# A small language-model layer: attention times V with v as the weights, in 32-column tiles

## The edit

P times V now takes the head's 32 columns of v as the weights (128 x 32) and streams the 128 columns of the transposed probabilities, so that the result comes out transposed, 32 partitions for each head, in the layout that the output projection reads. A second set of six matmuls with a 128 x 32 matrix of ones as weights gives the denominators, repeated over the 32 partitions of each head. VectorE takes the reciprocal of these 96 x 256 numbers and multiplies the 96 x 256 products, straight into oT. The two transposes of o and ScalarE's copy of oT are gone, v is stored without the columns of ones, and all steps are written out, with no loop.

```diff
@@ -25,7 +25,6 @@
 PARTS = [(k, 128, "hi") for k in range(KC)] + [(0, 128, "lo"), (1, 128, "lo")]
 HPB = HEADS // 2
 PB = 512
-VW = HD + 1
 GROUP = 4
 NG = B // GROUP
 GT = GROUP * T
@@ -50,7 +49,6 @@
 
 SPLIT_STEPS = {0: range(0, 2), 1: range(2, 4), 2: range(4, N0), 3: range(N0, N0 + 3),
                4: range(N0 + 3, N0 + 5), B - LEAD_EMB: range(N0 + 5, NCOEF)}
-STEADY = (LAG_X2 + 1, B - LEAD_EMB)
 
 
 DRAIN = B + LAG_S
@@ -126,12 +124,12 @@
         cos_part = sb("cos_part", [T, 2 * D])
         sin_part = sb("sin_part", [T, 2 * D])
         qkT = sb("qkT", [KH, 4 * T])
-        vaug = sb("vaug", [T, B * HEADS * VW])
+        v_sb = sb("v_sb", [T, B * D])
         nmax = sb("nmax", [T, HEADS])
         p = sb("p", [T, HEADS * T])
         pT = sb("pT", [T, HEADS * T])
-        rsum = sb("rsum", [T, HEADS])
-        o = sb("o", [T, D])
+        ones_hd = sb("ones_hd", [T, HD])
+        rsumT = sb("rsumT", [KH, 2 * T])
         oT = sb("oT", [KH, 2 * T])
         x2 = sb("x2", [T, D])
         x2_parts = sb("x2_parts", [T, 2 * D])
@@ -209,8 +207,6 @@
         pT_ps = sem("pT_ps")
         pT_done = sem("pT_done")
         pv_ps = sem("pv_ps")
-        o_done = sem("o_done")
-        oT_ps = sem("oT_ps")
         oT_done = sem("oT_done")
         ow_ps = sem("ow_ps")
         x2_norm = sem("x2_norm")
@@ -239,13 +235,7 @@
         def pipeline(eng, step, after=None):
 
 
-            for t in range(FIRST, STEADY[0]):
-                step(t)
-                if after:
-                    after(t)
-            with eng.Fori(STEADY[0], STEADY[1]) as t:
-                step(t)
-            for t in range(STEADY[1], LAST + 1):
+            for t in range(FIRST, LAST + 1):
                 step(t)
                 if after:
                     after(t)
@@ -333,7 +323,7 @@
             pool.memset(ident[:, :], 0.0).then_inc(pool_c, 1)
             pool.memset(ident_b[:, :], 0.0).then_inc(pool_c, 1)
             pool.memset(causal[:, :], 0.0).then_inc(pool_c, 1)
-            pool.memset(vaug[:, :].rearrange("p (n e) -> p n e", e=VW)[:, :, HD:VW], 1.0).then_inc(pool_c, 1)
+            pool.memset(ones_hd[:, :], 1.0).then_inc(pool_c, 1)
             pool.memset(half_neg[:, :], -0.5).then_inc(pool_c, 1)
             pool.memset(eps_sb[:, :], EPS).then_inc(pool_c, 1)
             pool.memset(ones9[:, :], 1.0).then_inc(pool_c, 1)
@@ -467,8 +457,7 @@
                     b = t
                     act.wait_ge(qkv_ps, 2 * b + 2)
                     act.wait_ge(rope_parts, 3 * b + 3)
-                    act.copy(vaug[:, bass.ts(b, HEADS * VW)].rearrange("p (h e) -> p h e", e=VW)[:, :, 0:HD],
-                             qkv[:, 2 * D:3 * D].rearrange("p (h e) -> p h e", e=HD)).then_inc(v_done, 1)
+                    act.copy(row(v_sb, b), qkv[:, 2 * D:3 * D]).then_inc(v_done, 1)
                 if is_row(t, LAG_S):
 
                     b = t - LAG_S
@@ -500,13 +489,6 @@
                     if later(t, LAG_S):
                         act.wait_ge(pv_ps, b)
                     act.copy(pT[:, :].rearrange("p (j n) -> p j n", j=HPB), s_all).then_inc(pT_done, 1)
-                if is_row(t, LAG_PV):
-
-                    b = t - LAG_PV
-                    act.wait_ge(oT_ps, b + 1)
-                    if later(t, LAG_PV):
-                        act.wait_ge(ow_ps, b)
-                    act.copy(oT[:, :], ps_pv[0:KH, 0:2 * T]).then_inc(oT_done, 1)
                 if is_row(t, LAG_X2):
 
                     b = t - LAG_X2
@@ -646,15 +628,12 @@
                 if is_row(t, LAG_PV):
 
                     b = t - LAG_PV
-                    pv3 = ps_pv[:, 0:HEADS * VW].rearrange("p (h e) -> p h e", e=VW)
                     dve.wait_ge(pv_ps, b + 1)
-                    dve.reciprocal(rsum[:, :].unsqueeze(2), pv3[:, :, HD:VW]).then_inc(rsum_done, 1)
+                    dve.reciprocal(rsumT[:, :], ps_pv[0:KH, 2 * T:4 * T]).then_inc(rsum_done, 1)
                     dve.wait_ge(rsum_done, b + 1)
                     if later(t, LAG_PV):
-                        dve.wait_ge(oT_ps, b)
-                    dve.tensor_tensor(o[:, :].rearrange("p (h e) -> p h e", e=HD), pv3[:, :, 0:HD],
-                                      rsum[:, :].unsqueeze(2).to_broadcast([T, HEADS, HD]), ALU.mult)\
-                       .then_inc(o_done, 1)
+                        dve.wait_ge(ow_ps, b)
+                    dve.tensor_tensor(oT[:, :], ps_pv[0:KH, 0:2 * T], rsumT[:, :], ALU.mult).then_inc(oT_done, 1)
                 if is_row(t, LAG_OW):
 
                     b = t - LAG_OW
@@ -847,11 +826,13 @@
                     pe.wait_ge(v_done, b + 1)
                     if later(t, LAG_PV):
                         pe.wait_ge(oT_done, b)
-                    for h in range(HEADS):
-                        s = 2 * (h % HPB) + h // HPB
-                        mm = pe.matmul(ps_pv[:, h * VW:(h + 1) * VW], pT[:, s * T:(s + 1) * T],
-                                       vaug[:, bass.ds(b * (HEADS * VW) + h * VW, VW)], start=True, stop=True,
-                                       skip_group_check=True)
+                    for denominators in (True, False):
+                        for h in range(HEADS):
+                            j, c = h % HPB, h // HPB
+                            s, col = 2 * j + c, (2 * denominators + c) * T
+                            weights = ones_hd[:, :] if denominators else v_sb[:, b * D + h * HD:b * D + (h + 1) * HD]
+                            mm = pe.matmul(ps_pv[j * HD:(j + 1) * HD, col:col + T], weights,
+                                           pT[:, s * T:(s + 1) * T], start=True, stop=True, skip_group_check=True)
                     mm.then_inc(pv_ps, 1)
                 if is_row(t, 0):
 
@@ -879,13 +860,6 @@
                     pe.wait_ge(w_lo, 4 + HC)
                     for m in HID_PE["inside"][t]:
                         hidden(0, m, m)
-                if is_row(t, LAG_PV):
-
-                    b = t - LAG_PV
-                    pe.wait_ge(o_done, b + 1)
-                    for c in range(2):
-                        mm = pe.transpose(ps_pv[0:KH, c * T:(c + 1) * T], o[:, c * KH:(c + 1) * KH], ident[:, :])
-                    mm.then_inc(oT_ps, 1)
                 if is_row(t, LAG_X2):
 
                     b = t - LAG_X2
```

## What the kernel has to compute

```python
def _layernorm(x, axis=-1, eps=1e-05): ...   # (x - mean) / sqrt(var + eps)

# x: (16, 128) token ids, mask: (16, 128) ones (used as segment ids); d = 192, 6 heads of 32, hidden 768
def _L0_tok_ref(token_ids, segment_ids, tok_table, seg_table, pos_table, gamma, beta):
    emb = tok_table[token_ids] + seg_table[segment_ids] + pos_table[:seq_len][None, :, :]
    ...
    out = (emb - mu) * jax.lax.rsqrt(var + EPS) * gamma + beta

def _L0_attn_ref(x, qA, qB, kA, kB, vA, vB, o_w):
    q = proj(qA, qB); k = proj(kA, kB); v = proj(vA, vB)      # (16, 6, 128, 32)
    q = q * cos + _rot(q) * sin
    k = k * cos + _rot(k) * sin
    att = jnp.einsum('bhqd,bhkd->bhqk', q, k) / math.sqrt(HD)
    att = jnp.where(causal, att, -jnp.inf)
    att = jax.nn.softmax(att, axis=-1)
    out = jnp.einsum('bhqk,bhkd->bhqd', att, v)
    out = out.transpose(0, 2, 1, 3).reshape(Bb, Tt, D_MODEL)
    return out @ o_w

def _L0_ffn_ref(x, w_fc, b_fc, w_proj, b_proj, alpha_e, alpha_r):
    C0, c0b, C1, c1b = _mixed_coeffs(alpha_e, alpha_r)
    h = new_gelu(jnp.einsum('bte,he->bth', x, w_fc * C0) + b_fc * c0b)
    return jnp.einsum('bth,eh->bte', h, w_proj * C1) + b_proj * c1b

h = _L0_tok_ref(...)
h = h + _L0_attn_ref(_layernorm(h, axis=-1), ...)
h = h + _L0_ffn_ref(_layernorm(h, axis=-1), ...)
```

## Where the time went without the edit

| | |
|---|---|
| time, median of 3 runs | 228.36 us (228.07 to 229.93) |
| the profiled execution's own time | 228.3 us |
| its span in the profile | 226.5 us |
| PE busy (matmuls) | 197.5 us, 87% |
| PEld busy (weight loads) | 172.5 us, 76% |
| DVE busy | 155.8 us, 69% |
| ACT busy | 108.5 us, 48% |
| POOL busy | 108.7 us, 48% |
| mean granted clock of TensorE | 0.97 |

### One profiled run, no edit

One profiled execution on the slowest core, in us unless ns is written; L12 is line 12 of the kernel. 1 busy time (PEld: TensorE's weight loads), 2 busy tenths in 40 slices (PEclk: granted clock), 3 DMA queues, 4 the chain that ended last, 5 costly groups with the idle time before them and its releaser, 6 DMA issues.

```text
span 226.5 us, 4570 instructions
## 1 busy us (share of the span) xinstructions
PE 197.5 (87%) x1364; PEld 172.5 (76%) x1364; DVE 155.8 (69%) x413; ACT 108.5 (48%) x284; POOL 108.7 (48%) x204
## 2 busy tenths in 40 slices
PE   0497798988986999999999999899589999999875
PEld 0485685976876988998889979787467898998774
DVE  0598569678868887788788874643499658586562
ACT  2254245648555568655876478543634323322200
POOL 3856988989897776678663521100393000000000
PEclk9999999999996999999999999999758999999999
DMA  6591010100100000000000000000000002002021
GB/s 158 123 325 41 17 39 1 36 14 24 35 0 4 0 0 0 0 0 0 0 0 0 3 1 0 3 0 0 1 0 3 0 0 69 3 0 69 0 87 52
DMA packets 4991, 6.28 MB, mean 28 GB/s; under 512 B 761, under 2 KB 4153, under 8 KB 4978
## 3 DMA queue, kind: packets, MB, share of 16 engines
q1 hardware_dynamic: 3794, 3.90, 5.4%
q0 software_dynamic: 768, 1.57, 2.6%
q10 hardware_dynamic: 416, 0.64, 1.3%
HBM read 4.54 MB, written 1.57 MB: 27 GB/s over the span
## 4 chain that ended last, share of the span: by engine, by line
PE 33%; DVE 9%; ACT 5%; issue 3%; POOL 1%; DVEq 0%; ACTq 0%; POOLq 0%
PE ps_qkv L790 9%; PE ps_s L918 6%; PE ps_x L790 3%; PE ps_pv L852 3%; PE ps_s L920 3%; PE ps_pv L918 2%; PE ps_ow L840 2%; DVE hT_lo L700 1%; ACT p L443 1%; DVE x_parts L578 1%; PE ps_s L827 1%; DVE hT_hi L698 1%; DVE x L572 1%; PE ps_pv L920 1%; POOL rstd L353 1%
## 5 line engine op out<-in xcount | busy, mean ns | idle before, releaser
L351 POOL TENSOR_TENSOR ve<-mv,eps_sb 128x1 f32<-128x1 f32 x48 | 10.6, 221 | 46.2 <-DVE mv L567 46.0
L443 ACT ACTIVATE p<-ps_s,nmax 128x128 f32<-128x128 f32 x96 | 26.6, 376 | 9.1 <-DVE nmax L643 9.1
L353 POOL TENSOR_TENSOR rstd<-ve,half_neg 128x1 f32<-128x1 f32 x48 | 28.6, 596 | 3.8
L918 PE MATMUL ps_s<-w_parts,hT_hi 128*128 128x384 f32 x72 | 22.0, 360 | 2.3 <-DVE hT_lo L700 1.3
L790 PE MATMUL ps_qkv<-wqkv_hi,x1T 128*128 128x288 f32 x96 | 20.7, 328 | 3.5 <-ACT qkT L495 3.1
L852 PEld LDWEIGHTS ps_pv<-vaug,pT 128*128 128x128 f32 x192 | 23.5, 192 | 0.1
L572 DVE TENSOR_SCALAR x<-H,mv,rstd 128x192 f32<-128x192 f32 (+1 forms) x32 | 14.8, 463 | 12.2 <-POOL rstd L353 12.1
L852 PE MATMUL ps_pv<-vaug,pT 128*128 128x33 f32 (+1 forms) x192 | 22.9, 270 | 0.0
L578 DVE TENSOR_TENSOR x_parts<-x,x_parts 128x192 fp32r<-128x192 f32 x32 | 14.7, 487 | 10.6 <-ACT x_parts L438 10.5
L862 PE MATMUL ps_qkv<-ident,cos_part 128*96 128x128 f32 x64 | 16.7, 297 | 4.3 <-DVE sin_part L635 4.2
L698 DVE CAST hT_hi<-h_act 128x512 fp32r<-128x512 f32 x24 | 11.8, 490 | 12.7 <-PE ps_pv L920 12.7
(11 more groups left out here) (127 smaller groups left out, 500.9 us busy)
## 6 DMA issues: line engine op xcount, KB each, us to landing
w<-in_w_fc SPq DMA_DIRECT2D x1, 1152.0 KB, 5.5
out<-H SPq DMA_DIRECT2D x3, 384.0 KB, 2.6
w<-in_w_proj SPq DMA_DIRECT2D x1, 576.0 KB, 7.0
rows_sb<-in_rows_in SPq DMA_DIRECT2D x1, 480.0 KB, 6.8
out<-H SPq DMA_DIRECT2D x4, 96.0 KB, 1.6
proj_sb<-in_qkv_low_rank ACTq DMA_DIRECT2D x1, 324.0 KB, 5.9
H<-in_tok_table,ids_seg_sb POOLq DMA_INDIRECT x16, 2.7
pos_rope_sb<-in_pos_rope ACTq DMA_DIRECT2D x1, 160.0 KB, 2.9
```

The source lines that it names most:

```text
L353: pool.tensor_tensor(rstd[k][:, :], ve[k][:, :], half_neg[:, :], ALU.pow)\
L443: e = act.activation(p[:, h * T:(h + 1) * T], s_bank[h // 2][:, (h % 2) * T:(h % 2 + 1) * T], ACT.Exp, bias=nmax[:, h:h + 1])
L918: pe.matmul(ps_y[r][:, 0:2 * D], hT["hi"][:, w], w1_parts[:, 2 * m * D:(2 * m + 2) * D], start=(m == 0), stop=(m == HC - 1), skip_group_ch ...
```

## A guess before measuring

TensorE set the pace before; VectorE, with 1.2 us of slack, was to set it after, at 8.2 to 8.6 us a step. 228.4 + 13 (steps) + 1 (ends) - 2 (written-out steps) = about 240 us, range 225 to 249.

## Measured

The kernel now needs 6.9% more time.

| | before | after |
|---|---|---|
| time, median of 5 runs | 228.14 us (227.84 to 229.93) | 244.75 us (243.80 to 246.81) |
| ratio after / before | | 1.069, 95% interval 1.063 to 1.075 |
| the profiled execution's own time, its span | 228.3, 226.5 us | 246.81, 245.0 us |
| PE, PEld busy | 197.5, 172.5 us | 196.7, 164.6 us |
| DVE busy | 155.8 us | 180.8 us |

The kernel became 6.9% slower. All ratios compare undisturbed runs, in which a few slower executions are left out, so a kernel's plain median can lie above what its ratio gives. The profiled execution after is the slowest of the five, 2.1 us above the median.

The account below looks back on a forecast made before the run.

Parts of the forecast that it names:

- The duration: VectorE's reciprocal of 256 columns, read as a slow iterated division at about 7 ns a column: 1.9 us instead of 0.19.
- VectorE's load: VectorE's work in a steady step: from 5.95 to 7.75 us, above the old step of 7.18 us.
- TensorE, forecast as about even: PV's 12 passes of 1.42 us become 24 taking 1.44 us if column tiles overlap; two transposes (0.38 us, partly overlapped) go.
- The rival that the column tiles would not overlap: PV on TensorE: 1.4 us more work a step, near 240 us by itself; no chance of its own given.
- The written-out steps: Steps without the loop give back a few tenths of a us each for seven steps, some 2 us.
- The steps as a whole: Some 11 fully loaded steps, each 1.0 to 1.4 us longer: 11 to 15 us, entered in the sum as 13.
- The ends: The emptier steps at both ends of the kernel: perhaps 1 us more.
- The rival, a fixed cost in the small reciprocal: VectorE's 34 ns are fixed, 256 columns take about 0.5 us: about 224 us; faster by over 1% was given 0.21.

## Review

### Why the prediction was right

The forecast was 240 us with a range of 225 to 249, and slower; it took 244.75. The main cause is the one it named: the reciprocal on VectorE grew from 6 to 256 columns and from 190 to 1738 ns, and made VectorE, until then with about 1.2 us of slack in a step of 7.2 us, the engine that sets the step. A plain copy in its place brought the changed kernel to 225.1 us, and the reciprocal alone, added to the kernel before with nothing that reads it, gave a ratio of 1.071 against the change's 1.069, with the same step of 8.28 us.

Point by point:

- The duration. It was read off two small rows, 34 ns for 5 more columns than a one-column operation (190 against 156 ns), as 1.9 us. It took 1.74 us. The copy of the same block took 413 ns, so the division costs 1.33 us and neither the size nor PSUM does. That the estimate came so close is partly luck: the two rows are different operations, and another small one of the kernel before, the aggregation of the layer norm's statistics from 6 columns to 2, took 182 ns, against which the reciprocal looks only 8 ns dearer.
- VectorE's load, predicted as 7.75 us a step. Measured 13.39 / 15 x 8.28 = 7.39 us, with 0.9 us of waits, mostly on GpSimd's rstd. The step was forecast at 8.2 to 8.6 us and took 8.28.
- TensorE, forecast as about even. PV takes 1.01 us in 24 passes where it took 1.26 in 12, and two transposes are gone: a little better than forecast (with the copy in the reciprocal's place, and the loops gone, the kernel came out some 3 us below the one before, ratio 0.986), but worth nothing here, because TensorE now waits 1.6 us a step for VectorE. The rival that the column tiles would not overlap did not happen: the PV passes follow each other every 0.042 us, while fp32 transposes, which also stream 128 columns, do so every 0.11 us.
- The written-out steps, booked as 2 us back. Against the kernel before, this term was too large: writing that one out gave a ratio of 0.999 (0.992 to 1.006), since its loop gap of 0.44 us lay on an engine with slack. Once VectorE sets the pace the gap counts: putting the loops back into the changed kernel cost 5.2 us, of which the longer passes explain about 2.7.
- The steps as a whole. 13 us more for them, less the 2 us of the loops, are 11; measured were 10.9 up to the last scores. The 13 were thus somewhat too many as well, and the two errors cancel.
- The ends, booked as 1 us more. This is the term that was mis-sized, and why the time came out 5 us above the forecast: behind the last scores the profiled execution lost 7.6 us, and the median execution, if its steps took as long, about 2 us less. Two things are in it. The reciprocals of the last two rows stand in line on the way to the end and cost about 2.7 us: with them alone the ratio was 0.999, with copies on all rows 0.986. The rest goes together with TensorE's clock, whose mean fell from 0.970 to 0.944 in the profiled executions. Over the five runs of the changed kernel the span rises from 241.9 to 245.0 us as (1 - clock) x span rises from 8.5 to 13.7 us, 0.6 us for each; the 13.7 - 6.8 = 6.9 us more than before are worth some 4 us by that, an estimate. With copies on the last two rows alone, and so with the slow steps before them, the clock near the end was still 0.69 and the kernel took 243.17 to 245.32 us, a gain too small to be told from the noise. The slow steps bring the low clock with them: one reciprocal more in the kernel before, and no other work for TensorE, took the mean clock from 0.963 to 0.985 (six of seven runs at 0.977 or above) down to 0.951 to 0.970. Why the low stretches come where they do stays open.

The rival, a fixed cost in the small reciprocal and thus a time near 224 us, had the right consequence to a wrong premise: with a cheap operation of the same size the changed kernel did take 225.1 us.

### What to carry to other kernels

Count what a change does to every engine that has little slack, not only to the one whose work it moves: here repeating six denominators over 32 partitions put 256 columns, where there had been 6, through an operation that costs about six times a copy's time for each column. A small row can warn of an operation's price for a column before the change (34 ns for 5 columns, 6.8 ns each, where 6.2 were measured), but a fixed cost looks the same at that width, so the estimate wants a rival and a wide range. A gap such as a loop's head has no fixed worth: 0.44 us of it was free while its engine had slack, and made a pass 0.38 us longer once that engine set the pace. And steps that keep TensorE waiting can cost more than their own length, in a lower clock and so in stretches that the change doesn't touch.

### What the runs showed of the hardware

The reciprocal is slow by the column: 190 ns for 128 x 6, 1738 ns for 96 x 256, so (1738 - 190) / 250 = 6.2 ns a column, from PSUM; from SBUF 96 x 256 took 1704 ns. A copy of 96 x 256 from PSUM took 413 ns, a two-source multiply 420 ns. The Trainium skill, "VectorE: DVE Perf Modes", section "First, the fixed hardware budget", says that the reciprocal is an iterated division with a repeat count of 8 on two of the ALU slices. The direction agrees with these rows; a count of 8 read as eight times an ordinary column, (941 - 156) / 767 = 1.02 ns by the reduction of 768 columns and the one-column operation of the kernel before, would be 8.2 ns, an estimate, and the measured 6.2 ns is less.

Matmuls with 32 weight columns that write different 32-partition strips of one PSUM bank overlap also in fp32 and with all 128 rows in use: 24 passes in 1.01 us, 0.042 us each, against 0.11 us from one fp32 transpose of 128 columns to the next, the nearest single stream in these traces. That is a factor of 2.6 with three strips, an estimate, since a transpose is not the same operation. The Trainium skill, "TensorE: Matmul & The Clock Gate", section "Measured speedup vs the span model", gives 2.38 for three column tiles with 512 columns; this trace agrees roughly.

TensorE's mean granted clock was lower in every kernel whose steps VectorE sets: 0.970 in the profiled execution before, 0.944 to 0.965 in the runs of the changed kernel, which took 246.81 and 243.80 us at these two ends, and 0.977 to 0.984 with the copy in the reciprocal's place. The 1.6 us waits themselves, from 105 to 120 us, passed at a clock of 1.00; most of the low stretches (0.50) came behind the attention steps, from 234 to 239 us among them.
